# First product on W_u alone, empty banks for the last panel's first step, and the last eight tiles in two halves

### Which function is being tuned?

```python
h = jnp.maximum(_layernorm(x, axis=-1), 0.0)          # x: 5120 x 64
u = par_u[0] * par_u[1] * (diag_u[:, None] * h[:2048] @ W_u) + h[:2048]
i = par_i[0] * par_i[1] * (diag_i[:, None] * h[2048:] @ W_i) + h[2048:]
e = jnp.concatenate([u, i], axis=0)
g = adj @ (adj.T @ e)                                 # adj: 5120 x 5120
mu = jnp.mean(g, axis=-1, keepdims=True)
var = jnp.var(g, axis=-1, keepdims=True)
out = x + (g - mu) * jax.lax.rsqrt(var + LN_EPS) * ln_gamma + ln_beta + h
```

### What was edited?

In the head ScalarE copies W_u into the second diagonal block as soon as W_u is there, and W_i in a copy of its own behind the first chunk's clip; each has its own semaphore. The parameters are taken ahead of the second chunk's square, the third chunk is turned between products 0 and 1, and VectorE's order of `var(1)` and the first product's scaling is exchanged. The first panel is loaded in 20 transfers of one pair of tiles in place of 10 of four tiles. In the last panel the first half step writes to banks `v_sum[0]`, `v_sum[1]`, `spare` and `h_sum[3]`, of which only `h_sum[3]` still holds sums of the step before, and VectorE takes that one first. Behind the last narrow step the adds, the sums, roots, reciprocals and products of the last eight tiles come in two halves of four tiles.

```diff
--- before.py
+++ after.py
@@ -89,13 +89,16 @@
         v_flip = bank("v_flip")
         spare = bank("spare")
 
         flip_bank = [h_sum[0], h_sum[1], v_sum[1], v_flip, spare]
-        late = [v_sum[0], v_sum[1], v_flip, spare]
-        fin_bank = [h_sum[0], h_sum[1], late[0], late[1]]
+        early = [v_sum[0], v_sum[1], spare, h_sum[3]]
+        late = [h_sum[0], h_sum[1], h_sum[2], v_flip]
+        fin_bank = [early[0], early[1], late[0], late[1]]
         last_bank = [late[2], late[3]]
 
         x_in = [sem(f"x_in{c}") for c in range(CHUNKS)]
-        w_in = sem("w_in")
+        w_u_in = sem("w_u_in")
+        w_i_in = sem("w_i_in")
         par_in = sem("par_in")
         cleared = sem("cleared")
         ones_ready = sem("ones_ready")
@@ -106,6 +109,8 @@
         last_ready = sem("last_ready")
         diag_in = sem("diag_in")
         norm_in = sem("norm_in")
+        first_in = [sem(f"first_in{u}") for u in range(PAIRS)]
         adj_in = [[sem(f"adj_in{b}_{k}") for k in range(GROUPS)] for b in range(2)]
         eps_ready = sem("eps_ready")
         pool_step = sem("pool_step")
@@ -185,6 +190,10 @@
             def load_x(c):
                 sp.dma_start(xr[:, chunk(c), :], tiles_of(x_users, x_items, CHUNK * c, CHUNK)).then_inc(x_in[c], 16)
 
+            def load_first(u):
+                sp.dma_start(work[:, 0, 2 * u:2 * u + 2, :],
+                             tiles_of(adj_users, adj_items, 2 * u, 2)[:, :, 0:W]).then_inc(first_in[u], 16)
             def load(p, k):
                 sp.dma_start(work[:, p % 2, LOAD * k:LOAD * k + LOAD, :],
                              tiles_of(adj_users, adj_items, LOAD * k, LOAD)[:, :, W * p:W * p + W]
@@ -192,7 +201,9 @@
 
             for c in range(CHUNKS):
                 load_x(c)
-            for p in range(PANELS):
+            for u in range(PAIRS):
+                load_first(u)
+            for p in range(1, PANELS):
                 for k in range(GROUPS):
                     if p >= 2:
                         sp.wait_ge(step_done, 2 * (p - 2) + (1 if k < 2 * WIDE // LOAD else 2))
@@ -273,10 +284,10 @@
         @block.scalar
         def _(act):
             act.wait_ge(cleared, 1)
-            act.dma_start(w_two[0:D, 0, 0:D], W_u).then_inc(w_in, 16)
+            act.dma_start(w_two[0:D, 0, 0:D], W_u).then_inc(w_u_in, 16)
             act.dma_start(diag[:, 0:TU], diag_u.rearrange("(p t) -> p t", t=TU)).then_inc(diag_in, 16)
             act.dma_start(diag[:, TU:T], diag_i.rearrange("(p t) -> p t", t=TI)).then_inc(diag_in, 16)
-            act.dma_start(w_two[0:D, 1, 0:D], W_i).then_inc(w_in, 16)
+            act.dma_start(w_two[0:D, 1, 0:D], W_i).then_inc(w_i_in, 16)
 
             act.wait_ge(eps_ready, 1)
             nc.scalar.activation(fin[:, 0, 0, 0:1], eps[:], ACT.Sqrt)
@@ -301,17 +312,20 @@
                 nc.scalar.activation(hv[:, chunk(c), :], hv[:, chunk(c), :], ACT.Relu).then_inc(clipped, 1)
 
             square(0)
-            act.wait_ge(w_in, 2 * 16)
-            nc.scalar.copy(w_two[D:P, :, D:P], w_two[0:D, :, 0:D]).then_inc(w_copied, 1)
+            act.wait_ge(w_u_in, 16)
+            nc.scalar.copy(w_two[D:P, 0, D:P], w_two[0:D, 0, 0:D]).then_inc(w_copied, 1)
             for c in range(CHUNKS):
                 take_turned(c)
-                if c + 1 < CHUNKS:
-                    square(c + 1)
                 if c == 0:
                     act.wait_ge(par_spread, 1)
                     nc.scalar.copy(par[:].rearrange("p k n -> p (k n)"), spare[:, 0:4]).then_inc(par_ready, 1)
+                if c + 1 < CHUNKS:
+                    square(c + 1)
                 root(c)
                 clip(c)
+                if c == 0:
+                    act.wait_ge(w_i_in, 16)
+                    nc.scalar.copy(w_two[D:P, 1, D:P], w_two[0:D, 1, 0:D]).then_inc(w_copied, 1)
 
             def take_v(p):
                 act.wait_ge(pair_added, PAIRS * (p + 1))
@@ -355,7 +369,10 @@
                 nc.scalar.activation(fin_square[:, TAIL, :].rearrange("p (b k d) -> p b k d", b=2, d=D)[:, half],
                                      last_bank[half][:].rearrange("p (k a d) -> p k a d", a=2, d=D)[:, :, 0],
                                      ACT.Square).then_inc(fin_squared, 1)
-            fin_root(TAIL)
+                act.wait_ge(fin_var, TAIL + half + 1)
+                part = slice(NARROW // 2 * half, NARROW // 2 * half + NARROW // 2)
+                nc.scalar.activation(fin[:, 1, TAIL, part], fin[:, 0, TAIL, part], ACT.Sqrt, bias=eps[:],
+                                     scale=1.0 / D).then_inc(fin_std, 1)
 
         @block.vector
         def _(dve):
@@ -392,14 +409,15 @@
             def take_h(p, narrow):
                 step = 2 * p + narrow
                 dve.wait_ge(step_done, step + 1)
-                for g in range(G):
+                for g in (3, 0, 1, 2) if step == LAST_STEP - 1 else range(G):
                     rows = h_acc[:, WIDE:WIDE + NARROW, g, :] if narrow else h_acc[:, 0:WIDE, g, :]
                     count = NARROW if narrow else WIDE
                     sums = h_sum[g][:, 0:count * SQ].rearrange("p (t r) -> p t r", r=SQ)
                     if p == 0:
                         nc.vector.tensor_copy(rows, sums).then_inc(h_taken, 1)
                     else:
-                        dve.wait_ge(h_taken, G * (step - 2) + g + 1)
+                        dve.wait_ge(h_taken, G * (step - 1))
                         nc.vector.tensor_tensor(rows, sums, rows, ALU.add).then_inc(h_taken, 1)
 
             center_rows(0)
@@ -414,8 +432,8 @@
             last.then_inc(gain_ready, 1)
             dve.wait_ge(gain_ready, 1)
             inverse(0)
+            var(1)
             take_product(0)
-            var(1)
             center_rows(3)
             inverse(1)
             take_product(1)
@@ -448,6 +466,14 @@
                     sums = banks[g][:, 0:count * SQ].rearrange("p (t r) -> p t r", r=SQ)
                     nc.vector.tensor_tensor(rows, sums, rows, ALU.add).then_inc(h_taken, 1)
 
+            def take_last(half):
+                dve.wait_ge(step_done, LAST_STEP + 3)
+                for g in range(G):
+                    rows = h_acc[:, WIDE + NARROW // 2 * half:WIDE + NARROW // 2 * half + NARROW // 2, g, :]
+                    sums = early[g][:, NARROW // 2 * SQ * half:NARROW // 2 * SQ * half + NARROW // 2 * SQ]
+                    nc.vector.tensor_tensor(rows, sums.rearrange("p (t r) -> p t r", r=SQ), rows,
+                                            ALU.add).then_inc(h_taken, 1)
             def fin_sum(m, squares):
                 dve.wait_ge(fin_squared, squares)
                 nc.vector.tensor_reduce(fin[:, 0, m, :], fin_square[:, m, :].rearrange("p (a d) -> p a d", d=D), AX_X,
@@ -465,7 +491,7 @@
                                         ALU.mult).then_inc(fin_scaled, 1)
 
             dve.wait_ge(h_taken, LAST_STEP * G)
-            take_part(h_sum, 0, 0, HALF)
+            take_part(early, 0, 0, HALF)
             fin_sum(0, 1)
             fin_sum(1, 2)
             fin_scale(0)
@@ -474,14 +500,35 @@
             fin_sum(2, 3)
             fin_sum(3, 4)
             fin_scale(2)
-            take_part(h_sum, 2, WIDE, NARROW)
+            take_last(0)
+            take_last(1)
             fin_scale(3)
-            fin_sum(TAIL, TAIL + 2)
-            fin_inverse(TAIL)
-            for half in range(2):
+            def last_sum(half):
+                part = slice(NARROW // 2 * half, NARROW // 2 * half + NARROW // 2)
+                dve.wait_ge(fin_squared, TAIL + half + 1)
+                nc.vector.tensor_reduce(fin[:, 0, TAIL, part],
+                                        fin_square[:, TAIL, :].rearrange("p (b k d) -> p b k d", b=2, d=D)[:, half], AX_X,
+                                        ALU.add).then_inc(fin_var, 1)
+            def last_inverse(half):
+                part = slice(NARROW // 2 * half, NARROW // 2 * half + NARROW // 2)
+                dve.wait_ge(fin_std, TAIL + half + 1)
+                nc.vector.reciprocal(fin[:, 2, TAIL, part], fin[:, 1, TAIL, part]).then_inc(fin_rstd, 1)
+            def last_scale(half):
+                part = slice(NARROW // 2 * half, NARROW // 2 * half + NARROW // 2)
+                dve.wait_ge(fin_rstd, TAIL + half + 1)
                 nc.vector.tensor_tensor(fin_z[:, TAIL, :].rearrange("p (b k d) -> p b k d", b=2, d=D)[:, half],
                                         last_bank[half][:].rearrange("p (k a d) -> p k a d", a=2, d=D)[:, :, 1],
-                                        over_d(fin[:, 2, TAIL, 4 * half:4 * half + 4]), ALU.mult).then_inc(fin_scaled, 1)
+                                        over_d(fin[:, 2, TAIL, part]), ALU.mult).then_inc(fin_scaled, 1)
+            last_sum(0)
+            last_inverse(0)
+            last_sum(1)
+            last_scale(0)
+            last_inverse(1)
+            last_scale(1)
             dve.wait_ge(fin_scaled, TAIL + 2)
```

(29 more changed lines are left out.)

### What does the profiler show before the change?

How to read it: one execution, slowest core, us unless ns; L and a number is a source line. 1 busy time by engine, 2 the same in 40 slices (tenths; PEclk the granted TensorE clock), 3 DMA queues, 4 the chain that set the end, 5 groups by cost and what they waited for, 6 DMA issues and landing times.

```text
span 396.1 us, 12418 instructions
## 1 busy us (share of the span) xinstructions
PE 376.5 (95%) x5826; PEld 222.4 (56%) x5826; DVE 288.6 (73%) x333; ACT 59.5 (15%) x155; POOL 39.7 (10%) x50
## 2 busy tenths in 40 slices
PE   3999699999999999999999999999999999998992
PEld 2766236644664565366446646644664575466881
DVE  4869719992986598298849848892985698298555
ACT  3430400040030004002200400030040004003211
POOL 4635900000000000000000000000000000000055
PEclk9999899999999999999999999999999999999998
DMA  8999999990997499399939957992996599200012
GB/s 258 390 386 382 386 387 387 387 362 18 389 386 285 167 387 386 127 328 386 349 104 390 387 188 265 387 387 60 393 387 253 201 388 387 92 2 2 5 56 79
DMA packets 55443, 108.39 MB, mean 274 GB/s; under 512 B 2368, under 2 KB 3392, under 8 KB 55392
## 3 DMA queue, kind: packets, MB, share of 16 engines
q1 hardware_dynamic: 54816, 107.49, 74.4%
q10 hardware_dynamic: 448, 0.05, 0.1%
q0 software_dynamic: 128, 0.07, 0.1%
HBM read 106.29 MB, written 1.31 MB: 272 GB/s over the span
## 4 chain that ended last, share of the span: by engine, by line
PE 91%; DVE 5%; DMA 1%; ACT 1%; ACTq 0%; issue 0%; POOL 0%; DVEq 0%; POOLq 0%
PE v_sum L522 42%; PE h_sum L551 32%; PE h_sum L578 9%; DVE work L390 3%; PE h_sum L510 2%; PE h_sum L565 2%; PE v_sum L565 2%; DMA w_two<-L_gnn_W_i_dram 1%; PE v_flip L530 1%; PE v_sum L622 1%; PE h_sum L622 1%; DVE fin L453 0%; DVE h_acc L449 0%; ACT v_rep L296 0%; PE v_flip L647 0%
## 5 line engine op out<-in xcount | busy, mean ns | idle before, releaser
L390 DVE STREAM_TRANSPOSE work<-work 128x1024 f32<-128x1024 f32 x200 | 227.5, 1205 | 0.0
L522 PE MATMUL v_sum<-work,e 128*64 128x256 f32 x1600 | 178.4, 382 | 0.0
L522 PEld LDWEIGHTS v_sum<-work,e 128*64 128x64 f32 x1600 | 113.4, 137 | 64.4 <-issue 10.0
L551 PE MATMUL h_sum<-work,v_rep 32*64 32x512 f32 x2304 | 127.3, 594 | 3.0 <-DVE work L390 3.0
L551 PEld LDWEIGHTS h_sum<-work,v_rep 32*64 32x64 f32 x2304 | 50.2, 133 | 75.5 <-issue 72.3
L403 DVE TENSOR_TENSOR h_acc<-h_sum,h_acc 128x512 f32<-128x512 f32 (+1 forms) x64 | 31.2, 550 | 72.1 <-PE h_sum L551 59.5
L318 ACT COPY v_t<-v_sum 128x256 f32<-128x256 f32 x10 | 3.7, 372 | 262.4 <-PE v_sum L522 262.4
L269 POOL TENSOR_TENSOR work<-work,gamma 128x512 f32<-128x512 f32 x4 | 5.1, 1274 | 332.4 <-DVE work L463 332.4
L578 PE MATMUL h_sum<-work,v_rep 32*64 32x256 f32 x1280 | 37.3, 377 | 0.0
L578 PEld LDWEIGHTS h_sum<-work,v_rep 32*64 32x64 f32 x1280 | 28.6, 131 | 7.6 <-issue 3.5
L332 ACT COPY v_rep<-v_flip 32x256 f32<-32x256 f32 x80 | 29.1, 364 | 1.2
(11 more groups left out here) (84 smaller groups left out, 124.6 us busy)
## 6 DMA issues: line engine op xcount, KB each, us to landing
work<-adj_dram SPq DMA_DIRECT2D x100, 1024.0 KB, 13.3
xr<-x_dram SPq DMA_DIRECT2D x5, 256.0 KB, 4.8
out_dram<-xr SPq DMA_DIRECT2D x8, 128.0 KB, 1.8
out_dram<-xr SPq DMA_DIRECT2D x1, 256.0 KB, 2.0
gamma<-L_gnn_ln_gamma_dram POOLq DMA_DIRECT2D x1, 32.0 KB, 5.0
beta<-L_gnn_ln_beta_dram POOLq DMA_DIRECT2D x1, 32.0 KB, 5.1
w_two<-L_gnn_W_u_dram ACTq DMA_DIRECT2D x1, 16.0 KB, 3.4
par_row<-L_gnn_par_u_dram POOLq DMA_DIRECT2D x1, 0.0 KB, 3.9
```

Source lines behind the costliest of these rows:

```text
L390: nc.vector.transpose(pair, pair).then_inc(pair_turned, 1)
L522: last = nc.tensor.matmul(v_sum[p % 2][D * h:D * h + D, 0:W // 2], e[:, t, :], work[:, p % 2, t, W // 2 * h:W // 2 * h + W // 2], start=t ...
L551: last = nc.tensor.matmul(h_sum[g][D * h:D * h + D, 0:WIDE * SQ].rearrange("d (b t r) -> d b t r", b=2, r=SQ), v_rep[SQ * g:SQ * g + SQ, s ...
```

### How long did it take before?

| | |
|---|---|
| time, median of 3 runs | 396.29 us |
| profiled execution, its own time | 397.91 us |
| its span in the profile | 396.1 us |
| PE busy | 376.5 us (95%) |
| DVE busy | 288.6 us (73%) |
| ACT busy | 59.5 us (15%) |
| chain that ended last, PE | 91% |
| chain that ended last, DVE | 5% |
| W_u, issue to landing | 3.4 us |

### What happened to the run time?

| | before | changed |
|---|---|---|
| median | 396.3 us (395.97 to 397.57, 4 runs) | 391.4 us (390.82 to 393.03, 4 runs) |
| profiled execution, its own time | 397.91 us | 391.52 us |
| its span | 396.1 us | 389.7 us |

What follows compares the result with a forecast made beforehand. The prediction took the chain of waits to bound the kernel, changed in three stretches: 2.1 + 0.8 + 0.55 = 3.45 us, from 396.29 to about 392.8 us, 8 times in 10 between 391.6 and 394.4.

Steps and rivals of the forecast that it cites:

- The head: a forecast of 2.1 us: Head: W_u copied alone starts the last head product near 12.6 instead of 14.64 us; the transposes move along, saving 2.1 us.
- The last panel's first step: a forecast of 0.8 us: Last panel: the first half step waits for one of VectorE's four adds and a copy ending at 364.00 us, saving 0.8 us.
- The last store: a forecast of 0.55 us: End: halves alone give 0.9 us, but two stores ahead in the queue leave the last store at most 0.55 us.
- the strongest risk: Head: later chunks lose the first's gain, transposes stay, halves cost VectorE more than they return; about 397.2 us, slower 0.03.

### Why was the prediction wrong: TensorE's rate in the head was taken as given?

**The main cause.** The change is worth 4.9 us in the medians (396.3 to 391.4 us) because it takes some 2.7 to 3 us of waits off the path and, on top of that, ends most of the half-rate work that TensorE does in the kernel before, in the head (what is done on the rows ahead of the first panel's sums) and in the first wide step (the first panel's 256 matmuls behind its sums and transposes). Keeping TensorE busy with five matmuls of no use in the old head, every other line as before, took the kernel from 396.22 to 393.78 us: about half of the whole gain, with W_u copied late and the work in its old order (the 95% interval of the ratio, 0.9923 to 1.0, just touches 1).

**What the half rate costs.** Two events make it. In the head, the same eight product matmuls took 2.07 us in one execution of the kernel before and 1.16 us in another; the first wide step began at 42.82 us in the one and at 40.78 us in the other, 2.0 us apart. Behind panel 0's sums TensorE idles until the transposes are done: 2.98 us in one trace and 2.02 us in the other, each ahead of a granted clock of 0.50 for about 3 us (1.2 in place of 2.4 GHz), and the wide step then took 15.38 and 15.47 us where 13.99 us is its time at the full clock: 1.4 to 1.5 us. Of 48 executions of the kernel before, 16 were near 394 us, 17 near 396 us and 15 near 398 us. This fits neither event, the fall of the clock alone, and both: the traces show the fall alone at 395.93 us and both at 397.91 us, and the mean granted clock is 0.996 to 0.999 in the first bunch and 0.992 to 0.994 in the other two. None of the kernel before near 394 us was traced, but one with the head of before and only the end changed was: 393.12 us, fast from the third chunk's turning on, and no fall of the clock behind an idle time of 1.53 us. In the changed kernel TensorE waits 0.55 us ahead of the first wide step, its products are fast from the second on, and three of its four times lie within 0.7 us. Against the lowest bunch of the kernel before (median 394.05 us) it is 2.65 us faster. By the reading above that is what the change gives where the kernel before is free of both events, and it is less than the 3.45 us forecast.

The profile's clock column reads 1.00 in the head of every execution traced, so that the slow products there are a matter of the clock is inferred from their doubled time and from the five matmuls of no use, not read; the fall ahead of the wide step is read. The Trainium skill (page "TensorE: Matmul & The Clock Gate", part 1, "What's actually happening") says that the lower clock is the default, that activity releases it, and that the moment differs from run to run. The two executions of one kernel agree with that, 2.07 and 1.16 us for the same product.

**The head: a forecast of 2.1 us.** I took the head's last product to start about 2 us earlier (near 12.6 us in place of 14.64 us) and everything behind it to move by as much. This is the step that failed, by the size of its term: the head and the loads alone, with the end as before, took the kernel to 392.53 us, 3.7 us under before. The reasoning on waits was right in its direction: the copy of W_u came 2.7 us earlier, the third chunk was turned earlier, and the transposes moved. But between the two profiled executions they moved by 4.7 us: 2.9 us because the head's last product starts earlier (14.64 to 11.74 us), 0.94 us because it takes 1.13 in place of 2.07 us, and 0.84 us because the 16 sums behind it take 1.88 in place of 2.72 us. Between the changed kernel (wide step at 38.61 us) and two executions with the old head whose third product ran fast (40.42 and 40.78 us), the head is worth 1.8 to 2.2 us, near the forecast; their first two products were still slow (3.50 and 3.76 us for 16 matmuls), so even this is not all waits. I subtracted the saving from a median that holds 2 us and more of half-rate work, as if TensorE's rate belonged to the instructions. The sign stood in the chain before: 2.07 us for eight matmuls in the head and 1.09 us for the same eight later, 15.38 us for the first wide step where the later ones take 13.92 us.

A limit was missing too. In the changed kernel the first wide step waits for the landing of the first panel's last pair of tiles (36.02 us) and no longer for the transposes, which would have let it begin near 38.1 us (an estimate from the scaling's end at 24.53 us and their 13.55 us before). Some 0.5 us is lost there, and by this trace a still faster head would gain nothing while the loads stay as they are.

**W_u copied at once.** With both matrices copied together again and all else changed, the time was 393.5 us against 391.4 us: 2.1 us, the largest single part found. It removes a wait, and with that wait TensorE's idle time before the first product (1.61 us with the joint copy, none to speak of without). About 0.9 us of the 2.1 us goes with the wait itself: the five executions with a mean granted clock of 0.995 or more have a median of 392.32 us. The rest comes from five executions at 0.987 to 0.992, which took 393.67 to 395.42 us; where in them the clock fell was not traced.

**The last panel's first step: a forecast of 0.8 us.** Right in its mechanism: with only one bank to be emptied first, the step began 0.81 us after VectorE's first add instead of 1.47 us, a gain of 0.66 us. Of this 0.29 us was gone again by the end of the third scaled product (the steps start 6.25 us apart, these products end 5.96 us apart).

**The last store: a forecast of 0.55 us.** Right, and for the reason given, that the last store follows two stores in the same queue: from the end of the third scaled product, ahead of the adds that the change cuts in halves, to the issue of the last store it is 6.13 us (381.05 to 387.18 us) against 6.69 us (387.01 to 393.70 us), 0.56 us less. VectorE is done at 386.85 us, but the two stores ahead in the queue are issued until 387.14 us. From the start of the first wide step to the end of the span, with the step counted at its full-clock time, the four traces with the changed end take 350.7 to 351.2 us and the four with the old end 351.8 to 352.4 us: about 1 us for the end together, where 1.35 us were forecast.

**The way in which the change could have lost.** I named it as the strongest risk that ScalarE's new order delays the second and third chunks. It did not: the second product started at 9.98 us and the third at 11.74 us, ahead of the old ones.

**What stays open.** How the early copy, the order of the turning and the finer loads share the head's gain was not taken apart beyond the copy's 2.1 us; with the first panel in ten transfers the time was 392.06 us, too near to 391.4 us to tell. What decides in which executions TensorE runs slowly was not tried. Idle time alone does not decide it in the head: the two traces of the kernel before have the same 0.69 us ahead of the third product, and the one that ran it fast had idled longer ahead of the first (1.83 against 1.45 us).

### What carries over to other kernels?

Before a saving is subtracted, compare the time of the same instruction in all stages: where matmuls of one shape take twice as long in one place, TensorE's rate is on the path there, and closing an idle stretch ahead of it can pay twice. Look at the spread of the time of before as well: if it falls into bunches, the median is a mix, and a change that keeps the engine busy can be worth the distance between them. Then look at what else the next step waits for: the head here was sped up until the loads held that step. A last store in a queue is as late as the stores ahead of it; halving the work behind it gains no more than that.

### What did the hardware show that I had not expected?

- The kernel before spread over 5 us (393.2 to 398.25 us in 48 runs), in three bunches, with nothing changed between them.
- An idle time of 2.02 us went ahead of a granted clock of 0.50 in one execution; one of 1.53 us did not in another, with the same head.
- Matmuls that compute nothing useful made a kernel faster: 393.78 us with five of them, 396.22 us without.
- The clock column read 1.00 in the head while matmuls there ran at half their later rate (2.07 and 1.09 us for eight).
